# Merging two row-normalisation stages into one pipeline, with weight pieces moved and one fold removed in the attention stage

## The edit

The second and third block become one, written out in 23 steps. Tile t is normalised, turned and multiplied five steps behind its spreading, and the deviations are formed in four sets of four tiles inside the pipeline. The sixth piece of each of the 16 routed experts is split in the attention block, so that the merged block splits 6 pieces, those of the shared expert. In the attention block the exponentials of q (128 by 512) are folded once on GpSimd instead of twice, and VectorE's sum reads 128 by 256 in place of 128 by 128. The matmuls of `aT` on TensorE move ahead of the projection of the keys within step 4, their evacuation on VectorE (`attention`) from step 5 to step 4, and the copy of `ss` to the head of step 3.

```diff
 
         GU, DN = 2 * NC * IC * P, IC * N
         PIECES = (GU + DN) // N
-        EARLY = PIECES - 1
-        LATER = [(r, PIECES - 1) for r in range(E)] + [(E, c) for c in range(PIECES)]
-        LATER_FIRST = 12
+        EARLY = PIECES
+        LATER = [(E, c) for c in range(PIECES)]
         w_hi = nc.dram_tensor("w_hi", [(E + 1) * P, GU + DN], f32).ap()
...
-            halves = sa("halves", [P, HEADS, D // 2])
-            quarters = sa("quarters", [P, 2, HEADS, D // 4])
+            folded = sa("folded", [P, 2, HEADS, D // 2])
...
                                                  start=False, stop=True).then_inc(qp_done, 1)
+                            if s == 4 and real(t, 0, 8):
+
+                                at_least(pe, gsb_done, t)
+                                at_least(pe, kv_copied, t + 1 if not isinstance(t, int) else min(t + 1, T))
+                                at_least(pe, ss_copied, t - 1)
+                                nc.tensor.sem_inc(passed)
+                                for h in range(HEADS):
+                                    d = C * (h % 2)
+                                    for i in range(2):
+                                        r = slice(C * i, C * i + C)
+                                        last = nc.tensor.matmul(po[(1 + parity + i) % 2][d:d + C, h // 2 * C:(h // 2 + 1) * C],
+                                                                g_sb[r, h * D:(h + 1) * D], mt[r, h, :], start=True, stop=True)
+                                last.then_inc(aT_done, 1)
...
-                                at_least(pool, quarters_ready, g - 1)
-                                nc.gpsimd.tensor_tensor(halves[:, :, :], e[:, :, 0:D // 2], e[:, :, D // 2:D],
+                                at_least(pool, rq_ready, g - 2)
+                                nc.gpsimd.tensor_tensor(folded[:, (s - 1) % 2, :, :], e[:, :, 0:D // 2], e[:, :, D // 2:D],
                                                         ALU.add).then_inc(half_summed, 1)
-                                at_least(pool, half_summed, g)
-                                at_least(pool, rq_ready, g - 2)
-                                nc.gpsimd.tensor_tensor(quarters[:, (s - 1) % 2, :, :], halves[:, :, 0:D // 4],
-                                                        halves[:, :, D // 4:D // 2], ALU.add).then_inc(quarters_ready, 1)
...
-                            if s == 5 and real(t, 0, 8):
+                            if s == 4 and real(t, 0, 8):
                                 attention(t, parity)
+                            if s == 3 and real(t, 0, 16):
+                                at_least(dve, ssq_done, t - 1)
+                                nc.vector.tensor_copy(at(ss, t - 2), po[parity][:, 0:2 * NC]).then_inc(ss_copied, 1)
...
-                                at_least(dve, quarters_ready, g)
-                                own.link(nc.vector.reduce_sum(sumq[:, k, :], quarters[:, (s - 1) % 2, :, :], axis=AX))
+                                at_least(dve, half_summed, g)
+                                own.link(nc.vector.reduce_sum(sumq[:, k, :], folded[:, (s - 1) % 2, :, :], axis=AX))
...
+        SET, FIRST_NORM = 4, 5
+        STEPS = FIRST_NORM + T + 2
+
+        def normed_at(k):
+
+            t = k - FIRST_NORM
+            return t if 0 <= t < T else None
+
         with nc.Block() as block:
             @block.sync
             def _(sp):
-                store_later(sp, 0, LATER_FIRST, later_a)
+                store_later(sp, 0, len(LATER), later_a)
 
             @block.gpsimd
             def _(pool):
-                split_later(pool, 0, LATER_FIRST, later_a)
+                split_later(pool, 0, len(LATER), later_a)
 
             @block.scalar
             def _(act):
                 act.wait_ge(norm_ready, 1)
 
-                def factors(k, place):
+                def factors(k):
                     at_least(act, spread, k - 1)
-                    source = at(r_all, k) if isinstance(k, int) else at(r_all, k).rearrange("p a k -> p (a k)")
-                    nc.scalar.activation(rt[:, place, :, :], source.unsqueeze(2).broadcast_to([P, 2 * NC, C]),
+                    nc.scalar.activation(rt[:, k % 2, :, :], r_all[:, k, :].unsqueeze(2).broadcast_to([P, 2 * NC, C]),
                                          ACT.Copy).then_inc(rt_ready, 1)
 
-                staged(nc.scalar, ((factors, 0),), 3)
+                def copy(t):
+                    act.wait_ge(y_turned, t + 1)
+                    at_least(act, lg_done, t - 1)
+                    nc.scalar.activation(yT[:, t % 2, :, :].rearrange("p c n -> p (c n)"), psum[2 + t % 2][:, :],
+                                         ACT.Copy).then_inc(yT_ready, 1)
+
+                def store(t):
+                    act.wait_ge(lg_done, t + 1)
+                    nc.scalar.activation(lg[:, t, :], psum[4 + t % 2][:, 0:24], ACT.Copy).then_inc(lg_copied, 1)
+
+                factors(0)
+                for k in range(STEPS):
+                    if k + 1 < T:
+                        factors(k + 1)
+                    if normed_at(k) is not None:
+                        copy(normed_at(k))
+                    if normed_at(k - 2) is not None:
+                        store(normed_at(k - 2))
 
             @block.tensor
             def _(pe):
-                def spreading(k, place):
-                    at_least(pe, rt_ready, k + 1)
+                def spreading(k):
+                    pe.wait_ge(rt_ready, k + 1)
                     at_least(pe, x_normed, k - 1)
                     for i in range(NC):
-
-                        last = nc.tensor.matmul(psum[place][:, i * P:(i + 1) * P],
-                                                rt[:, place, 2 * i:2 * i + 2, :].rearrange("p b c -> p (b c)"),
+                        last = nc.tensor.matmul(psum[k % 2][:, i * P:(i + 1) * P],
+                                                rt[:, k % 2, 2 * i:2 * i + 2, :].rearrange("p b c -> p (b c)"),
                                                 ident, start=True, stop=True)
                     last.then_inc(spread, 1)
 
-                staged(nc.tensor, ((spreading, 0),), 3)
+                def turn(t):
+                    pe.wait_ge(y_ready, t + 1)
+                    at_least(pe, yT_ready, t - 1)
+                    for c in range(NC):
+                        last = nc.tensor.transpose(psum[2 + t % 2][:, c * P:(c + 1) * P],
+                                                   y2[:, t % 2, c * P:(c + 1) * P], ident)
+                    last.then_inc(y_turned, 1)
+
+                def logits(t):
+                    pe.wait_ge(yT_ready, t + 1)
+                    at_least(pe, lg_copied, t - 1)
+                    for c in range(NC):
+                        last = nc.tensor.matmul(psum[4 + t % 2][:, 0:24], yT[:, t % 2, c, :], w24_sb[:, c, :],
+                                                start=(c == 0), stop=(c == NC - 1))
+                    last.then_inc(lg_done, 1)
+
+                spreading(0)
+                for k in range(STEPS):
+                    if k + 1 < T:
+                        spreading(k + 1)
+                    if normed_at(k) is not None:
+                        turn(normed_at(k))
+                    if normed_at(k - 1) is not None:
+                        logits(normed_at(k - 1))
 
             @block.vector
             def _(dve):
@@ -901,22 +942,49 @@
                 rsqrt(own, flat, rflat, ln_tmp[:, 0, :], ln_tmp[:, 1, :])
                 nc.vector.tensor_copy(ln_tmp[:, 0, 0:1], rflat[:, 0:1]).then_inc(norm_ready, 1)
 
-                def scale(k, place):
-                    at_least(dve, spread, k + 1)
-                    nc.vector.tensor_tensor(scaled[:, place, :], at(o_all, k), psum[place][:, :],
+                def scale(k):
+                    dve.wait_ge(spread, k + 1)
+                    nc.vector.tensor_tensor(scaled[:, k % 2, :], o_all[:, k, :], psum[k % 2][:, :],
                                             ALU.mult).then_inc(x_normed, 1)
 
-                def update(k, place):
-                    at_least(dve, x_normed, k + 1)
-                    nc.vector.scalar_tensor_tensor(out=at(x_all, k), in0=scaled[:, place, :],
-                                                   scalar=gain0[:, :], in1=at(x_all, k),
-                                                   op0=ALU.mult, op1=ALU.add).then_inc(updated, 1)
+                def update(k):
+                    dve.wait_ge(x_normed, k + 1)
+                    nc.vector.scalar_tensor_tensor(out=x_all[:, k, :], in0=scaled[:, k % 2, :], scalar=gain0[:, :],
+                                                   in1=x_all[:, k, :], op0=ALU.mult, op1=ALU.add).then_inc(updated, 1)
+
+                def norm(t):
+                    at_least(dve, y_turned, t - 1)
+                    nc.vector.tensor_scalar(y2[:, t % 2, :], x_all[:, t, :], mv[:, t, 0:1], rstd[:, t:t + 1],
```

(69 more changed lines are left out.)

## What the kernel has to compute

```python
# sublayer 1: gated attention, softmax of q over features, of k over columns
qh = jax.nn.softmax(qh, axis=-2) * SCALE
kh = jax.nn.softmax(kh, axis=-1)
context = jnp.einsum('bhdn,bhen->bhde', kh, vh)
out = jnp.einsum('bhde,bhdn->bhen', context, qh)
out = jnp.einsum('bcn,oc->bon', out.reshape(b, HIDDEN, -1), Wo) + bo[None, :, None]
norm = jnp.maximum(jnp.sqrt(jnp.sum(out * out, axis=1, keepdims=True)), 1e-12)
return out / norm * g * np.sqrt(DIM)
...
# sublayer 2: layernorm(x), then 24 logits for each row
x_norm = x * jax.lax.rsqrt(jnp.mean(x * x, axis=-1, keepdims=True) + RMS_EPS)
H_res_logits = (x_norm @ W_res.T).reshape(B, T, n, n) + H_res_base
H_pre_logits = x_norm @ W_pre.T + H_pre_base
H_post_logits = x_norm @ W_post.T + H_post_base
H_res = sinkhorn_log(H_res_logits)
...
# sublayer 4: a mixture of 16 experts of which each row takes 4, and one shared expert
```

## Where the time went without the edit

| | |
|---|---|
| time, median of 3 runs | 1538.89 us (1538.77 to 1541.96) |
| the profiled execution, its time / its span | 1540.22 / 1538.4 us |
| busy: TensorE, VectorE, ScalarE, GpSimd | 1206.7, 1006.7, 768.4, 791.4 us |
| granted TensorE clock, mean of the span | 0.878 |

### Its profile

One profiled execution on the slowest core, in us unless ns is written; L12 is line 12 of the kernel. 1 busy time (PEld: TensorE's weight loads), 2 busy tenths in 40 slices (PEclk: granted clock), 3 DMA queues, 4 the chain that ended last, 5 costly groups with the idle time before them and its releaser, 6 DMA issues. The chain is left out here.

```text
span 1538.4 us, 30292 instructions
## 1 busy us (share of the span) xinstructions
PE 1206.7 (78%) x8231; PEld 943.1 (61%) x8231; DVE 1006.7 (65%) x2612; ACT 768.4 (50%) x1833; POOL 791.4 (51%) x863
## 2 busy tenths in 40 slices
PE   4789999999999966900039765777999999988997
PEld 3566666666666655900039733445888878767885
DVE  7987788877787749388977678786333333332338
ACT  4677777777777731367745353110333333332331
POOL 4788888888888834400026363001355554544440
PEclk9999999999999975555569897568999999998998
DMA  7343344443444325560000002304669789999977
GB/s 246 103 145 113 109 142 138 136 130 109 129 131 143 118 92 169 191 232 0 0 1 0 0 0 75 119 2 193 169 111 273 167 221 262 270 266 262 263 166 273
DMA packets 92025, 218.05 MB, mean 142 GB/s; under 512 B 15200, under 2 KB 15456, under 8 KB 87328
## 3 DMA queue, kind: packets, MB, share of 16 engines
q1 hardware_dynamic: 73440, 172.17, 32.6%
q0 software_dynamic: 18496, 44.78, 14.8%
HBM read 125.29 MB, written 91.62 MB: 141 GB/s over the span
## 5 line engine op out<-in xcount | busy, mean ns | idle before, releaser
L1689 POOL DMA_INDIRECT xg<-normed,token_of x79 | 77.6, 982 | 235.3 <-DVE slot_weight L2152 115.9
L2133 DVE TENSOR_TENSOR xt_lo<-bank,xt_hi 128x512 fp32r<-128x512 f32 x89 | 61.5, 691 | 178.0 <-ACT xt_hi L1940 178.0
L1696 POOL DMA_INDIRECT routed<-out_sb,comb x79 | 125.4, 1588 | 78.2 <-DMA routed<-out_sb,comb 58.2
L1806 PE MATMUL bank<-ring_hi,xt_hi 128*128 (+1 forms) x356 | 149.7, 420 | 12.7 <-SPq L1626 10.5
L1806 PE MATMUL bank<-ring_hi,xt_lo 128*128 (+1 forms) x356 | 142.2, 399 | 0.0
L1806 PE MATMUL bank<-ring_lo,xt_hi 128*128 (+1 forms) x356 | 141.0, 396 | 0.0
L694 DVE TENSOR_REDUCE nmax<-bank 128x1 f32<-128x512 f32 x128 | 88.0, 687 | 74.7 <-PE bank L435 73.9
L598 POOL TENSOR_TENSOR halves<-eq 128x256 f32<-128x256 f32 x128 | 105.9, 827 | 58.7 <-ACT eq L557 58.6
L1922 ACT ACTIVATE silu<-bank 128x256 f32<-128x256 f32 x95 | 36.6, 385 | 196.9 <-PE bank L1806 196.9
L608 POOL TENSOR_TENSOR pq_sb<-eq,rq 128x512 f32<-128x512 f32 x128 | 133.5, 1043 | 0.0
L1224 PE MATMUL bank<-pre,y 128*128 128x128 f32 x128 | 17.9, 285 | 142.1 <-DVE y L1283 142.1
(11 more groups left out here) (349 smaller groups left out, 3595.5 us busy)
## 6 DMA issues: line engine op xcount, KB each, us to landing
ring_hi<-w_hi SPq DMA_DIRECT2D x18, 1536.0 KB, 8.2
ring_lo<-w_lo SPq DMA_DIRECT2D x18, 1536.0 KB, 13.1
w_hi<-piece_hi SPq DMA_DIRECT2D x80, 256.0 KB, 2.1
w_lo<-piece_lo SPq DMA_DIRECT2D x80, 256.0 KB, 2.4
piece<-in_wgu SPq DMA_DIRECT2D x64, 256.0 KB, 3.7
routed<-zeros SPq DMA_DIRECT2D x34, 256.0 KB, 3.0
comb<-routed SPq DMA_DIRECT2D x32, 256.0 KB, 4.9
ct<-in_ctx_kv SPq DMA_DIRECT2D x16, 256.0 KB, 3.6
```

The lines of the kernel that those rows point to most:

```text
L1689: G.indirect_dma_start(xg[:, j % 4, :], None, normed, bass.IndirectOffsetOnAxis(index, 0)).then_inc(xg_loaded[j % 4], 16)
L1696: G.indirect_dma_start(routed[a % 2], bass.IndirectOffsetOnAxis(row_to[:, a:a + 1], 0), out_sb[:, a % 3, :], None, compute_op=ALU.add).the ...
L1806: last = nc.tensor.matmul(gu_bank[n % 2][:, :].rearrange("p (r m i) -> p r m i", r=1, m=2), v[:, c, :], w[:, :, :, c, :], start=(c == 0 an ...
```

## On the chip

New time over old: 0.9861, so faster.

The changed kernel takes 1522.33 us (median of 4 runs, 1515.59 to 1526.38) against 1540.43 us of the kernel before beside it: ratio 0.9861, 95% interval 0.9837 to 0.9885, a gain of 18 us or 1.4%. The profiled execution took 1520.37 us, its span is 1518.4 us.

The account below looks back on a forecast made before the run. TensorE at a low clock was taken to bound the merged block (61 us against VectorE's 51) and to be busy most of the attention block; 1539 - 14 (merge) - 6 (attention) = 1519 us, between 1503 and 1534.

Parts of the forecast that it names:

- the 6.1 us that VectorE had waited for the second fold, against longer sums: Attention block: VectorE's 6.1 us wait set against 128 sums, 0.29 us each, that read twice as much.
- 14 off for the merge: Merged block: slower engine's 61 us replaces 74, saving 13, or 20 if TensorE's clock rises and VectorE sets pace; took 14.
- 6 off for the attention: Attention block: net 6 us saved, from waits of 11.3 and 6.1 us against longer sums and a fuller step 4.
- two waits against longer sums: Attention block: TensorE's 11.3 us for aT's evacuation and VectorE's 6.1 us for the second fold, against sums reading twice as much.
- were hidden behind it, and are small change for it: Merged block: the 16 weight pieces moving out were hidden behind it and small change; no separate size given.
- TensorE, with 61 us against VectorE's 51, sets the pace: Merged block: if its clock stays low, TensorE's 61 us against VectorE's 51 sets the pace, saving 13 us.
- The term that was put at nothing: Merged block: the first deviations, counted as work outside the two stretches that stays as before.
- the earlier aT pays, and step 4 of VectorE gets fuller: Attention block: aT's evacuation, awaited 11.3 us by TensorE in 14 tiles, comes a step earlier; VectorE's step 4 gets fuller.
- The feared loss of 0.5 us a tile: Attention block, slower case: longer sums and fuller step 4 delay the keys' maxima 0.5 us a tile, 8 in all.
- The rival that was named: Merged block in series behind late VectorE takes 92 us; with 8 us attention delay, 1547 us; chance of slower 0.10.

## Review

### Why the forecast came out right, and which of its steps did not

**The cause of the gain.** The kernel went from 1540.43 to 1522.33 us. Two things together shortened the stretch from the attention's end to the logits from 92.4 to 80.8 us: the blocks were merged, and 16 of 22 weight pieces left them. Neither gives it alone. With the merge and all 22 pieces the stretch took 91.6 us, with two blocks and 6 pieces 87.5 us, and the medians of these two kernels, 1533.55 and 1532.19 us, tell the same. With the merge and 22 pieces of which GpSimd, from the third on, split only 16 of 512 columns, while the transfers stayed whole, the stretch took 77.7 us. So the pieces cost about 11 to 14 us inside the merged block, by the work of GpSimd and not by their traffic. VectorE pays for it: its busy time in the block was 72.42 us with 22 pieces, 59.12 with 6 and 57.38 with the narrow split; its update of 128 by 512 took 1.05 us on average with 22 pieces, 0.74 with 6 and 0.73 with the narrow split, and an instruction on 128 by 4 took 1.11 us instead of 0.17 while GpSimd subtracted.

**The rest of the gain.** The attention block ends 5.6 us earlier. With the evacuation of aT put back to step 5, and its matmuls to the end of step 4, the block ended at 559.8 us in place of 554.6, and TensorE again waited 10.0 us for it (11.3 in the kernel before). So the earlier aT is worth 5.2 us, all but what the scatter covers: without it the block ends about where it did in the kernel before (560.2 us), with the single fold and the sixth piece in place. With two folds it ended at 553.3 us, and with 5 pieces at 553.7 and 555.4, both within the scatter of some 2 us. The forecast also counted the 6.1 us that VectorE had waited for the second fold, against longer sums; neither can be seen in the block's end.

**The time.** Forecast were 1519 us, 14 off for the merge and 6 off for the attention; measured were 1522.33 us, and in the profile 11.7 and 5.6. The sum held, but for the 14 us this is partly luck: the forecast drew them from the overlap of the two engines and set the pieces at next to nothing, and the overlap without the move of the pieces gave 0.8 us. The 6 us for the attention block came from aT nearly alone, where the forecast had set two waits against longer sums.

**Step that failed: that the 16 pieces which left the block "were hidden behind it, and are small change for it".** They were hidden in the sense that no engine waited for them, but they lengthened VectorE's instructions. The row was there beforehand: in the block of the kernel before the update took 0.97 us on average, and single updates between 0.73 and 1.71 us. The forecast took VectorE's busy 36.97 of 37 us for work, when part of it was standing behind GpSimd: with two blocks and without the 16 pieces VectorE was busy 53.08 us in place of 62.87, for the same instructions. The forecast got the sum nearly right because the change removed the pieces at the same time.

The Trainium skill bears on this: its page "SBUF — State Buffer", section "Who interferes with whom", says that VectorE and GpSimd share one pair of ports under an exclusive lock, that a VectorE instruction with two SBUF inputs contends with a GpSimd instruction that reads SBUF, and that one with a single SBUF input outside the two-port modes does not. The trace agrees for three kinds of instruction. The update, which reads two SBUF operands, went from 0.73 to 1.05 us; the scaling, which reads one from SBUF and one from PSUM, took 0.685 us with 6 pieces and 0.682 with 22; `bn_stats`, with one input, 0.686 and 0.684. But one input is no safe sign: the normalisation, which reads one tile from SBUF, went from 0.523 to 0.761 us, and the instruction of 1.11 us has one input too; no trace here shows in which mode they ran. The page also says that DMA never contends with a compute engine: with whole transfers and a narrow split the update was at 0.73 us.

**Step that was mis-sized: that TensorE, with 61 us against VectorE's 51, sets the pace.** TensorE was busy 59.16 us, and VectorE 59.12. The term that was put at nothing is the deviations. Formed in four sets instead of one they add 36 VectorE instructions (173 against 137), and VectorE's busy time was 6.0 us longer merged than in two blocks with the same 6 pieces (59.12 against 53.08 us). Over all five kernels with the merged block its length is VectorE's busy time and 19.2 to 21.6 us more, while its distance to TensorE's busy time runs from 21.6 to 31.5 us: in these five the block followed VectorE. A step without deviations could run at TensorE's pace, 4.26 us at the granted clock 0.50 (584.26 to 588.52 us), in which VectorE waited 1.72 us for TensorE; the next, which also forms four deviations, took 4.97 us, and VectorE began the one behind it without a wait for TensorE. The granted clock rose in part of the block: 0.50 from 584.3 to 593.5 us, in which TensorE was busy without a gap, and 0.84 in the 14.7 us behind. In three kernels with the same merged block and 6 pieces the mean clock was 0.63, 0.66 and 0.70 and the time 80.8, 82.3 and 78.2 us, so a difference of 4 us there says nothing.

**Step that held: the earlier aT pays, and step 4 of VectorE gets fuller.** The timeline of VectorE shows it, before and after; the time between two rows is a tile:

```profile
305.89 0.76 DVE L685 TENSOR_TENSOR aT<-bank,rsk 128x256 f32<-128x256 f32 x2
...
338.59 0.76 DVE L685 TENSOR_TENSOR aT<-bank,rsk 128x256 f32<-128x256 f32 x2
```

```profile
300.77 0.76 DVE L678 TENSOR_TENSOR aT<-bank,rsk 128x256 f32<-128x256 f32 x2
...
332.83 0.76 DVE L678 TENSOR_TENSOR aT<-bank,rsk 128x256 f32<-128x256 f32 x2
```

This tile takes 32.06 us instead of 32.70. The tile before is one of three longer ones; most took 32.5 us, and after the change all but the first and the last took 32.1, so 0.4 us are saved in each, about the 5.6 us in 14 of them. With aT put back late they took 32.4 us, with two folds 32.1. Step 4 grew from 3.71 to 4.22 us, as was feared, and the two steps behind it fell from 4.69 and 4.57 to 4.26 and 4.20. The feared loss of 0.5 us a tile came true in one step and was paid back in the next two.

**The rival that was named, a merged block in which norm, turn, copy and logits run in series,** did not come about: TensorE ran without a gap from 584.3 to 593.5 us. But its time, 92 us, is what the merge gives with all pieces left in the block (91.6 us), for another reason.

**What stays open.** The earlier copy of `ss` was not tried alone. How much of the merge's 6.7 us at 6 pieces (87.5 against 80.8 us) comes from the overlap is known only to within the scatter of the merged block, 5.2 to 9.3 us; the mean clock was 0.63 in both executions, but it moves from run to run. The kernel with the narrow split (77.7 us) ran once; its distance of 13.9 us to the whole split is far beyond the scatter of some 4 us.

### What to carry to other kernels

When VectorE looks saturated, compare the mean of one instruction with its shortest instance before counting its busy time as work: where GpSimd works on SBUF beside it, part of that time can be a wait in disguise. Off-path work on GpSimd belongs beside a stage in which TensorE binds, and not beside one that VectorE binds with instructions which such a comparison shows lengthened, in this case the updates, the normalisations and a chain of tiny ones; here 16 pieces cost nothing that could be seen in the attention block, where TensorE was busy 404.68 of 440 us, and 11 us in the merged block. And here the merge of a VectorE-bound with a TensorE-bound stage was worth its overlap only after such waits were gone. Work that the merge itself adds, like deviations formed in four sets instead of one, belongs into the sum of the engine that does it.

### What the runs showed that was not expected

A tiny VectorE instruction can be held to the end of a large GpSimd one: 128 by 4 elements took 1.11 us instead of 0.17, and ended within 0.02 us of a GpSimd subtraction of 1.27 us. With 22 pieces the first step that forms four deviations took 7.1 us (571.28 to 578.35 us), against about 5 us where GpSimd was idle (588.52 to 593.49 us in the changed kernel). Three lengthened instructions cover the difference: this one, another on 128 by 4 with 0.61 us instead of 0.17, and the update with 1.77 us instead of 0.74.

TensorE stayed at the granted clock 0.50, which is 1.2 GHz, for 9.2 us in which it was busy without a gap, and for 37 us in the kernel before, while in the attention block it was at 1.00 with 404.68 of 440 us busy.
